# Ends of the two routed layers laid into the next layer's schedule, and experts chosen for pairs of heads, in a four-layer cross-attention and expert kernel

**Trace summary.** How to read it: one execution, slowest core, us unless ns; L and a number is a source line. 1 busy time by engine, 2 the same in 40 slices (tenths; PEclk the granted TensorE clock), 3 DMA queues, 4 the chain that set the end, 5 groups by cost and what they waited for, 6 DMA issues and landing times.

```text
span 1686.0 us, 38925 instructions
## 1 busy us (share of the span) xinstructions
PE 1397.7 (83%) x12511; PEld 1079.4 (64%) x12511; DVE 1145.0 (68%) x3358; ACT 815.7 (48%) x1792; POOL 431.0 (26%) x753
## 2 busy tenths in 40 slices
PE   4899999978999979998966746688849899898977
PEld 2577777765666658777755625566636677776654
DVE  4788888876766668888865437643338877787861
ACT  1666666654333346666642222322217655566642
POOL 2000000011111223433322367533241322222321
PEclk7999999989999989999978967699959999999999
DMA  8999000000000210000001100131100000000000
GB/s 228 283 113 112 0 0 0 0 1 1 1 1 0 67 49 5 3 3 6 4 4 43 36 25 20 52 97 41 55 25 2 2 0 0 0 0 0 0 2 25
DMA packets 109761, 55.08 MB, mean 33 GB/s; under 512 B 44593, under 2 KB 102578, under 8 KB 109474
## 3 DMA queue, kind: packets, MB, share of 16 engines
q1 hardware_dynamic: 106146, 46.53, 14.6%
q0 software_dynamic: 3520, 7.31, 1.3%
HBM read 27.09 MB, written 26.74 MB: 32 GB/s over the span
## 4 chain that ended last, share of the span: by engine, by line
PE 54%; DVE 21%; issue 10%; POOL 5%; ACT 4%; SPq 2%; DMA 1%; POOLq 1%; DVEq 1%; ACTq 0%
PE bank L1610 46%; PE bank L1614 8%; DVE PTs L2376 4%; DVE negm L2362 2%; DVE Pm L2356 2%; DVE VxF L797 2%; DVE negm L2365 2%; ACT Pm L1446 1%; SPq L893 1%; ACT PTs L1400 1%; POOL token_rows_by_expert L1123 1%; DVE st L2146 1%; POOLq L665 1%; POOL yn L1334 1%; DVE OT L2136 1%
## 5 line engine op out<-in xcount | busy, mean ns | idle before, releaser
L1446 ACT ACTIVATE Pm<-bank,negm 128x256 f32<-128x256 f32 x528 | 221.2, 471 | 214.4 <-DVE negm L2365 123.3
L1610 PE MATMUL bank<-kT,Qz 64*128 64x256 f32 (+2 forms) x1568 | 307.4, 411 | 15.8 <-ACT Pm L1446 6.4
L1614 PE MATMUL bank<-ident,Pm 128*128 128x128 f32 x1568 | 237.1, 286 | 63.9 <-DVE PTs L2376 59.9
L2376 DVE TENSOR_TENSOR PTs<-bank,PTs 128x512 f16<-128x512 f32 x384 | 251.3, 682 | 40.4 <-ACT PTs L1400 39.7
L1614 PEld LDWEIGHTS bank<-ident,Pm 128*128 128x128 f32 x1568 | 178.9, 145 | 141.1 <-issue 96.9
L1610 PEld LDWEIGHTS bank<-kT,Qz 64*128 64x128 f32 (+1 forms) x1568 | 188.6, 193 | 96.2 <-issue 54.1
L1400 ACT ACTIVATE PTs<-bank 128x512 f16<-128x512 f32 (+1 forms) x388 | 215.8, 591 | 3.4 <-PE bank L1614 3.3
L1610 PEld LDWEIGHTS bank<-VxF,PTs 128*128 128x128 f16 (+1 forms) x4672 | 186.1, 101 | 11.9 <-DVE PTs L2376 3.4
L1610 PE MATMUL bank<-VxF,PTs 128*128 128x65 f16 (+3 forms) x4672 | 190.2, 189 | 2.5 <-DVE PTs L2376 2.3
L1446 ACT ACTIVATE Pm<-Pm,negm 128x256 f32<-128x256 f32 x256 | 109.7, 497 | 117.1 <-DVE negm L2356 89.9
L2365 DVE TENSOR_REDUCE negm<-bank 128x2 f32<-128x512 f32 x136 | 93.6, 688 | 40.3 <-PE bank L1610 37.0
(11 more groups left out here) (317 smaller groups left out, 2184.1 us busy)
## 6 DMA issues: line engine op xcount, KB each, us to landing
token_rows_by_expert<-trash SPq DMA_DIRECT2D x10, 1782.0 KB, 17.8
Qz<-token_rows_by_expert SPq DMA_DIRECT2D x62, 66.0 KB, 1.8
Qz<-expert_rows_by_token SPq DMA_DIRECT2D x12, 256.0 KB, 3.1
R<-in_L_ffn_ew SPq DMA_DIRECT2D x2, 1024.0 KB, 7.1
R<-in_L_ffn_w SPq DMA_DIRECT2D x1, 2048.0 KB, 9.5
R<-in_L_xattn_Wkv SPq DMA_DIRECT2D x2, 768.0 KB, 6.4
R<-in_L_ffn_w SPq DMA_DIRECT2D x1, 1408.0 KB, 11.9
R<-in_L_xattn_Wq SPq DMA_DIRECT2D x2, 512.0 KB, 3.9
```

Of the source, the lines that this page charges most:

```text
L1446: last = act.activation(masked, masked if A.mask == "full" else bank[k % 2][:, qt * S:(qt + 1) * S], ACT.Exp, bias=negm[:, k % 4, qt:qt + ...
L1610: return pe.matmul(o, l, r, start=start, stop=stop)
L1614: return pe.transpose(o, i, ident[0:n, 0:n])
L2376: dve.tensor_tensor(PTl[:, k % 4, :], bank[2 + k % 2][:, :], PTh[:, k % 4, :], ALU.subtract).then_inc(s.pt[1].sem, 1)
```

**Timings so far.**

| What | us |
|---|---|
| device time, median | 1691.09 |
| the profiled execution: its time, span of its trace | 1687.73, 1686.0 |
| busy TensorE, VectorE, ScalarE, GpSimd | 1397.7, 1145.0, 815.7, 431.0 |
| layer 2's tail, one chunk on VectorE: sums, statistics, aggregate | 1.13, 0.87, 0.38 |
| the same on GpSimd: scale, power, rows | 0.20, 1.06, 3.24 |
| layer 3's tail, one chunk on VectorE: two sums, statistics, aggregate | 1.13, 1.14, 0.87, 0.38 |
| turn of a chunk on TensorE, its write to `xnT` on ScalarE | 1.09, 0.60 |
| one scatter of GpSimd, and the issue time behind it | 0.96, 0.30 |
| TensorE busy from 968 to 1002, from 1234 to 1264 | 11.62, 9.99 |
| granted clock in these two stretches | 0.62, 0.52 |
| granted clock from 1046 to 1062, from 1264 to 1349 | 0.61, 1.00 |
| TensorE, VectorE busy from 1302 to 1349 | 41.65, 38.66 |

**Reference program.**

```python
x = x + _L0_xattn_ref(_layernorm(x), ctx_768, ..., mask)      # 16 heads of 64
x = x + _L0_ffn_ref(_layernorm(x), ...)                       # 8 experts, 2 chosen, and a shared one
x = x + _L1_xattn_ref(_layernorm(x), ctx_768, Wq, Wk, Wv, Wo) # 16 heads of 8
x = x + _L1_ffn_ref(_layernorm(x), ...)                       # 8 experts, 1 chosen, times its probability
x = x + _L2_xattn_ref(_layernorm(x), ctx_768, ...)            # one head of 128 for each sequence
x = x + _L2_ffn_ref(_layernorm(x), ...)                       # 8 experts, 2 chosen, weighted
x = x + _L3_xattn_ref(_layernorm(x), ctx_768, mask, ...)      # 16 heads of 64 and a null key, norms before and after
x = x + _L3_ffn_ref(_layernorm(x), ...)                       # quantised weights and low-rank parts
return x
```

**Patch.** It touches the two ends and the attentions behind them. `token_tail`, `ffn_end` and the two boundaries go. Their parts become steps: `sums` (VectorE adds in place into `x` and takes statistics, GpSimd computes `rst` and `nmt`), `srows` (ScalarE makes the rows as scale and bias), `tokens` (TensorE turns, ScalarE writes). The steps of chunk 0, in layer 3 also those of chunk 1 but its turn, stand ahead of the first query projection, the others among the first heads. All four chunks of results are loaded into their own buffers at once. In layer 3 the heads' rows are also made by ScalarE, choice and rank are made for two heads at a time, `ln` and `choose` stand a turn behind what they need, the scatters have a semaphore for each of four row buffers, and the masking of the context on GpSimd goes from ahead of the heads to behind the last scatter. Two of five preparation steps of layer 4's feed-forward weights (`PREP3[3:5]`) move from the early part into the first heads of layer 4.

```diff
 def att_schedule(A, first, last):
+            if first and A.null:
+                st += {0: [("prep", 3), ("sums", 1)], 1: [("prep", 4), ("srows", 1), ("sums", 2)],
+                       2: [("tokens", 1), ("srows", 2), ("sums", 3)],
+                       3: [("tokens", 2), ("srows", 3), ("tokens", 3), ("tokensread", 0)]}.get(p, [])
 def att_prologue(A):
-    return [("q", 0), ("q", 1), ("q", 2)] + ([("sn", 0)] if A.null else [])
+    return ([("sums", 0), ("srows", 0), ("tokens", 0)] if A.null else []) + [("q", 0), ("q", 1), ("q", 2)] + (
+        [("sn", 0)] if A.null else [])
 def single_schedule(A):
-    st = [("q", j) for j in range(4)]
+    st = [("sums", 0), ("sums", 1), ("srows", 0), ("tokens", 0), ("srows", 1), ("q", 0)]
     for i in range(A.nh + 6):
-        if 6 <= i:
-            st.append(("rank", i - 6))
         if i < A.nh:
             st += [("scores", i), ("softmax", i)]
         if 1 <= i <= A.nh:
             st.append(("turn", i - 1))
+        if 3 <= i <= A.nh + 2:
+            st.append(("rows", i - 3))
         if 2 <= i <= A.nh + 1:
             st += [("av", i - 2), ("norm", i - 2)]
-        if 5 <= i <= A.nh + 4:
-            st.append(("choose", i - 5))
-        if 4 <= i <= A.nh + 3:
-            st += [("ln", i - 4), ("rows", i - 4)]
+        st += SINGLE.get(i, [])
     return st
+PAIRS = B // 2
+SINGLE = {0: [("tokens", 1), ("q", 1), ("sums", 2)], 1: [("srows", 2)], 2: [("tokens", 2), ("q", 2), ("sums", 3)],
+          3: [("srows", 3)], 4: [("tokens", 3), ("q", 3), ("ln", 0)], 5: [("ln", 1)], 6: [("ln", 2), ("choose", 0)],
+          7: [("rank", 0), ("ln", 3)], 8: [("choose", 1), ("ln", 4)], 9: [("rank", 1), ("ln", 5)],
+          10: [("ln", 6), ("choose", 2)], 11: [("rank", 2), ("ln", 7)], 12: [("choose", 3)], 13: [("rank", 3)]}
...
 sync: loads of the results
-                    if c >= 2:
-                        need(sp, r.added, 4 * (c - 1))
                     for j in range(F.k):
-                        sp.dma_start(yg2[:, c % 2, j, :, :],
+                        sp.dma_start(yg[:, c, j, :, :],
...
 pool
+            def numbers(stats, value, m, r, n, scale, offset, done, chain):
+                need(pool, stats, value)
+                plain(pool)
+                pool.tensor_scalar(n, m[:, :, 0], -1.0, None, ALU.mult)
+                chain(pool.tensor_scalar(r, m[:, :, 1], scale, offset, ALU.mult, ALU.add))
+                chain(pool.tensor_tensor(r, r, neghalf[:, 0:m.shape[1]], ALU.pow))
+                pool.tensor_tensor(n, n, r, ALU.mult).then_inc(done.sem, 1)
...
+                        for h in range(A.nh + 5):
+                            if h < A.nh:
+                                head_numbers(h)
+                            if h == 0:
+                                last_rows[3](link)
+                            if h < 4:
+                                ids(h)
+                            if h >= 5:
+                                scatter(h - 5)
+                                if 2 <= h - 5 < 6:
+                                    ids(h - 3)
                         loaded(pool, "mask")
+                        need(pool, s.ring.filled, len(att_early(A)))
+                        for j in range(4):
+                            need(pool, r.spread[j], 16 * 4 * (B // 4))
...
-                        for h in range(A.nh):
-                            need(pool, s.stats, h + 1)
-                            if h >= 2:
-                                need(pool, s.ring.filled, 2 * h + 9)
-                                need(pool, r.rows, h - 1)
-                            normalise(2, s.stats, h + 1, s.yn, 1.0, EPS, link, 2 * (h % 2))
...
-                            if h >= 3:
-                                scatter(h - 3)
-                        for h in range(A.nh - 3, A.nh):
-                            scatter(h)
...
 activation
+                        elif kind == "srows":
+                            F = FFN[A.n - 1]
+                            need(act, ffn_s[F.n].numbers, k + 1)
+                            for t in range(4):
+                                last = act.activation(ytail[:, k, t, :], x[:, 4 * k + t, :], ACT.Identity,
+                                                      bias=nmt[:, k, t:t + 1], scale=rst[:, k, t:t + 1])
+                            last.then_inc(ffn_s[F.n].yn.sem, 1)
...
+                        elif kind == "rows":
+                            at = 2 * (k % 2)
+                            need(act, s.numbers, k + 1)
+                            if k >= 2:
+                                need(act, s.ring.filled, ln_filled(A, k - 2))
+                            for t in range(2):
+                                last = act.activation(yn[:, at + t, :], x[:, 2 * k + t, :], ACT.Identity,
+                                                      bias=nmr[:, at + t:at + t + 1], scale=rstd[:, at + t:at + t + 1])
+                            last.then_inc(s.yn.sem, 1)
+                            r = routed_s[2]
+                            if k >= 4:
+                                need(act, r.spread[k % 4], 16 * 4 * (k // 4))
+                            need(act, s.yn, k + 1)
+                            move(xr[k % 4][:, :, :, 0:D],
+                                 yn[:, at:at + 2, :].unsqueeze(2).to_broadcast([P, 2, 2, D])).then_inc(r.rows.sem, 1)
...
 vector
+                        elif kind == "choose" and A.n == 2:
...
+                            for t in range(4):
+                                last = dve.max(mx[:, t, :], lg[:, t, :])
...
+                            for t in range(4):
+                                last = dve.max_index(mi[:, t, :], mx[:, t, :], lg[:, t, :])
...
-            def token_tail(F):
+            def tail_sums(F, c, chain):
                 s, r = ffn_s[F.n], routed_s[F.n]
-                for c in range(NCH):
-                    xn = xn8[c % 2]
-                    need(dve, s.yn, c - 1)
...
+                need(dve, r.tail[c], 16 * F.k)
+                for j, share in enumerate((c_p0, c_p1)[0:F.k]):
                     for t in range(4):
+                        row = x[:, 4 * c + t, :]
+                        last = dve.scalar_tensor_tensor(row, yg[:, c, j, t, :], share[:, 4 * c + t:4 * c + t + 1], row,
+                                                        ALU.mult, ALU.add)
+                    chain(last)
...
 every engine, after a routed feed-forward part
                     early(ATT[n + 1])
-                    token_tail(FFN[n])
-                    boundary(dve, "dve", n + 1)
```

More of the change, by code:

```diff
@@ L85, in __init__ @@
         self.stored = [at(f"stored{j}") for j in range(RING)]
-        self.tail = [at("tail0"), at("tail1")]
-TOKEN_NAMES = (["onehot", "rank", "rank_read", "slots", "choices", "exped", "table", "rows", "ids", "scattered", "added",
-                "turned", "high", "low", "h", "silu", "g", "y", "y_read", "tail0", "tail1"]
+        self.tail = [at(f"tail{c}") for c in range(NCH)]
+        self.spread = [at(f"spread{j}") for j in range(4)]
+TOKEN_NAMES = (["onehot", "rank", "rank_read", "slots", "choices", "exped", "table", "rows", "ids", "scattered",
+                "turned", "high", "low", "h", "silu", "g", "y", "y_read", "tail0", "tail1", "tail2", "tail3",
+                "spread0", "spread1", "spread2", "spread3"]
                + [f"loaded{j}" for j in range(8)] + [f"stored{j}" for j in range(8)])
@@ L727, in all_fills, with ln_filled @@
             return sum(step[0] in FILLS for k in parts for step in kind_steps(A, k))
+        def ln_filled(A, k):
+            return [m for kind, j, m, _ in steps(A, 0, "single") if (kind, j) == ("ln", k)][0] + 1
         def batches(eng, A, body):
@@ L981, in block_rows_at @@
                 nb = n_blocks(F)
-                need(sp, r.scattered, 16 * NT * F.k)
+                if F.n == 1:
+                    need(sp, r.scattered, 16 * NT)
+                else:
+                    for j in range(4):
+                        need(sp, r.spread[j], 16 * 4 * (B // 4))
                 need(sp, r.table, 1)
@@ L1119, in scatter @@
                             need(pool, r.ids, k + 1)
-                            need(pool, r.slots, k + 1)
+                            need(pool, r.slots, k // 2 + 1)
                             for t in range(2):
@@ L1205, in null_key @@
                     if kinds == "prologue":
+                        need(pool, ffn_s[2].lne, 1)
                         pool.tensor_copy(xnb, xnT[:, 0:S]).then_inc(s.xnb.sem, 1)
@@ L1215, in null_key @@
                     for kind, k, m, base in steps(A, b, kinds):
-                        if kind == "null":
+                        if kind == "sums":
+                            last_rows[k](chain)
+                        elif kind == "null":
                             at = (2 * k) % 4
@@ L1324, in routed_by_token @@
                         in_=yb2[:, i % RING, :], in_offset=None).then_inc(r.stored[i % RING].sem, 16)
```

(101 more changed lines are left out.)

196 lines of the change are left out of this document (95 added, 101 removed).

**Outcome.** The edit hardly moved the run time (-0.4%).

The changed kernel takes 1685.74 us (median of 6 runs, 1683.9 to 1687.26) against 1691.9 us before (6 runs, 1690.98 to 1695.06): a ratio of 0.996, 95% interval 0.9947 to 0.9973. That is 6 us faster where 41 were forecast, and outside the forecast range.

What follows compares the result with a forecast made beforehand. Chains between engines, with no engine at its peak, were taken to bound the changed ends. 24 us off at layer 2's end and 17 at layer 3's made 41: 1691 - 41 = 1650 us, 8 times in 10 between 1633 and 1670.

Steps and rivals of the forecast that it cites:

- The starts: Ends of layers 2 and 3: next layer's first scores near 985 us (22 us earlier) and about 1237 us (27 us earlier).
- from the first scores to the first slots: Layer 3's heads: first slots seven turns after the first scores, at 3.1 to 4 us a turn, so 1010 to 1013 us.
- the 32 scatters: Layer 3's attention, GpSimd: 0.96 + 0.30 us each with last heads' numbers between, 44 us; last issued near 1057 instead of 1082.6.
- counter-case: Layer 3: ScalarE's wait for scatters holds up softmax and turns, 14 turns some 126 us instead of 75, ending 1703; slower: 0.03.
- what layer 4 gives back: Layer 4's first batch takes over three chunks' sums, turns and preparation, both engines over 80% busy: 10 us back, 17 us off.

**Why the prediction was wrong.**

**The main cause.** The change does start the heads some 20 us earlier at both ends. It is only 6 us faster because that head start does not reach what ends the stage. Layer 3's attention ends with GpSimd's 32 scatters of token rows. The forecast had the last of them near 1057 us; it was issued at 1087.32 us, later than the 1082.58 of before. Two things did this. First, the scatters took 54.5 us from first to last start, where 44 were forecast: the four later heads' row copies on ScalarE wait for an earlier scatter to land, and stand in its queue ahead of the write of the turned rows from which the third pair's experts are chosen. With eight row buffers instead of four, nothing else changed, the scatters took 43.6 us, and the kernel 1676.41 us instead of 1685.74. Second, the first scatter came at 1032.85 us, 21 us later than forecast and 4 later than before, although the first scores came 20 us earlier. With the eight buffers kept and the experts chosen head by head again, in GpSimd's order of before, it came 47.9 us behind layer 2's first sums instead of 58.9; the kernel's time did not show this gain.

**The starts were right.** Forecast were first scores near 985 and 1237 us, measured 986.8 and 1241.4. From the first sums of layer 2's end to the first scores it took 11.5 us, where one chunk's sums, numbers, rows, transpose and projection had been added up to 11.

**The step that failed: from the first scores to the first slots.** Slots are the places in the experts' regions that a scatter needs; a turn here is one head's pass in the schedule. The prediction gave layer 3's heads 3.1 to 4 us a turn and the first slots after seven turns, near 1012 us, which leaves the other three chunks' steps among the heads less than 1 us a turn. The turns took 5.8 us, and the first scatter started at 1032.85. Each chunk's steps are a chain through VectorE, GpSimd, ScalarE, TensorE and ScalarE, and each engine takes them in the schedule's order, so the heads between them wait too. With all four chunks put ahead of the heads the first heads' turns fell back to some 3 us, but the first scatter came no earlier (59.1 us behind the first sums, against 57.5 to 58.9 in three kernels with the steps among the heads): in the order that was run the steps cost the first scatter the same in either place. The pairs came on top: the first choice has to wait for a second head and stands a turn further back, and GpSimd's first scatter stands behind two more heads' numbers. Both with eight buffers, the first scatter gained 2.7 us of this with choice, rank and scatter a turn earlier, and 11.0 with the choice for single heads and GpSimd's order of before. The other 10 us or so of the 21 are not taken apart.

**The mis-sized term: the 32 scatters.** 44 us were forecast, from 0.96 us and 0.30 us of issue apiece and some numbers between them. It was 54.5 us, and 43.6 once the row buffers no longer ran out, so the sum itself was right and the wait was missing. The forecast's own counter-case had ScalarE's wait for landings in it, as what could slow the turns; it held up the choice instead, with TensorE idle 12.69 us and GpSimd 8.94. The Trainium skill, "PSUM — Partial Sum Buffer", section "Engine vs sequencer instructions", says that the queues of ScalarE, VectorE and GpSimd are strict first in, first out; the trace agrees, with ScalarE writing the turned rows at 1060.65, right behind the copy that had stood waiting until 1060.11.

**The other mis-sized term: what layer 4 gives back.** Its first scores came 27.8 us sooner behind the last results (22.5 instead of 50.3 us), as forecast, but 10 us were given back in the forecast and 18.1 in fact: the first five turns took 39.9 us instead of 21.8. So 9.7 us stayed instead of 17. The forecast had counted the work moved there, and VectorE's busy time did rise by 11.9 us (28.4 instead of 16.5); it had left out waits and the clock. In the two slowest turns, 10.4 us each, TensorE stood idle 5.20 and 3.27 us ahead of the transpose of a chunk's rows. The eight score matmuls behind each of these two waits took 2.08 us and the others 1.13, and the granted clock was 0.83 of full speed over the five turns, where it had been 1.00: part of them ran at 1.2 instead of 2.4 GHz. With all chunks ahead of the heads, and the two preparation steps still among them, the five turns took 25.9 us at a granted clock of 1.00, and the end as a whole was 4.4 us shorter in the trace. So the steps among the heads cost more than the same steps ahead of them; how much of that is waiting and how much is the clock was not told apart, and the times of the two kernels do not differ clearly (1683.99 and 1685.74 us).

**The account.** In the profiled executions: 4.7 us lost in layer 3, 9.7 won at the end of layer 3, and about 2 lost near the end, where layer 4's last 36 output matmuls took 6.92 us instead of 4.26; together 2.8 us of span (1686.0 to 1683.2). The medians differ by 6 us, since the profiled execution before, 1687.73 us, was quicker than each of the six timed ones (1690.98 to 1695.06). In all seven traces of kernels with the change these 36 matmuls took 5.6 to 7.1 us; with one trace of before it stays open whether that is the change.

**What stays open.** The times do not tell the choice for single heads from that for pairs once there are eight buffers (1674.24 and 1676.41 us). Its scatters ended 5.2 us earlier, but the first expert block began only 0.7 us earlier, because the masking of the context, which the change put behind the scatters, then ran beside VectorE. A kernel with that masking elsewhere was not run, nor one with the heads' rows made by GpSimd as before, nor one with all four chunks' sums in front.

**What to carry to other kernels.**

Ask of a head start where the stage ends, and follow it to that engine: here nothing before the first scatter counted for itself, only the first slot and the gaps between scatters. A step that waits for a transfer must not stand ahead of a step that the same transfers' successors need, in the queue of the same engine; here four more buffers removed the wait. Batching two items into one chain delays the first result by the second item: here pairs packed the scatters more tightly (43.6 us instead of 49.4) but started them 11 us later, and the time came out the same.

**What the runs showed of the hardware.**

A GpSimd operation can hold up a small VectorE operation until its own end. With the choice for single heads a 128x16 `TENSOR_SCALAR` on VectorE took 3.46 us and a `TENSOR_TENSOR` 1.63 us, both until the end of a GpSimd operation of 4.49 and 1.90 us beside them, where they take 0.16 and 0.17 us with GpSimd idle (the kernel after), and also beside one of its scatters (with eight row buffers). Not every operation is held: the `RECIPROCAL` between the two took 0.25 us beside the second of these GpSimd operations, and 0.25 us without. The Trainium skill, "SBUF — State Buffer", section "SBUF: two separate sides", says that a GpSimd operation and a VectorE operation that runs in a two-port mode or has two inputs in SBUF (this one only against a GpSimd operation that reads SBUF) take a shared pair of ports under an exclusive lock, held for the whole instruction; the trace agrees for the `TENSOR_TENSOR`, whose two inputs lie in SBUF. Whether the `TENSOR_SCALAR` ran in such a mode no run here shows.
